# A field-attention tower: the last field's transpose, the middle exponential and the tail in another order

## What was changed

In the front the last field is transposed behind the second unit instead of the first, right ahead of the first chunk, and ScalarE copies it ahead of the second ReLU. In the middle the scores of step 11 are made one unit group later, with those of 12 and 13; the exponentials of the middle stage stand behind the ReLU of unit (14, 0) instead of (14, 1); and VectorE's first sum of parts of step 14 stands behind the fold. The row maximum takes the minimum of the two halves directly, by two operations, without copying the other half first. In the tail VectorE scales the sums of step 14 before the last row maximum; ScalarE scales those of step 15; `spread_row` uses three pairs of banks in turn; and the first two layer-1 matmuls stand behind the last pooling.

```diff
--- before.py
+++ after.py
@@ -41,6 +41,7 @@
 IDX_COLS = GROUP_COL + STEPS
 
 CHUNKS = ((1,), (2,), (3,), (4, 5), (6, 7, 8), (9, 10, 11), (12, 13, 14, 15))
+LAST_TURNED_AT = (0, 1)
 CHUNK_AT = {0: ((1, 0), (3, 1)), 1: ((2, 2),), 2: ((3, 3),), 4: ((1, 4),), 7: ((1, 5),), 10: ((1, 6),)}
 
 
@@ -59,10 +60,10 @@
 EARLY_SETS = sum(1 for of in SETS if of[0] < STAGES[EARLY][1])
 SET_AHEAD_OF_SCORES, SET_BEHIND_SCORES = {(14, 0): 0, (15, 0): 2}, {(14, 1): 1}
 SCORES_AT = {(4, 1): (0, 1, 2), (7, 1): (3, 4, 5), (10, 1): (6, 7, 8), (12, 1): (9, 10),
-             (13, 1): (11,), (14, 0): (12, 13), (15, 0): (14,)}
+             (14, 0): (11, 12, 13), (15, 0): (14,)}
 FULL = (15,)
 EARLY_MAX_AT, EARLY_FOLD_AT = 12, 13
-EXP_AT = {(11, 0): EARLY, (14, 1): MIDDLE, (15, 0): LATE}
+EXP_AT = {(11, 0): EARLY, (14, 0): MIDDLE, (15, 0): LATE}
 WARM_UPS = (10, 2, 0)
 BY_VECTOR = ((15, 1), (15, 2))
 
@@ -184,6 +185,7 @@
         ones_ready = sem("ones_ready")
         pick_ready = sem("pick_ready")
         own_sums_ready = sem("own_sums_ready")
+        last_sums_ready = sem("last_sums_ready")
         sums_done = sem("sums_done")
         inv_ready = sem("inv_ready")
         folded = sem("folded")
@@ -241,16 +243,16 @@
 
         RELS_BY_SCALAR = UNITS * STEPS - 1
 
-        L1_GROUP, SPREAD_GROUPS = (UNITS * STEPS - 3) % X_GROUPS, ((UNITS * STEPS - 1) % X_GROUPS, (UNITS * STEPS - 2) % X_GROUPS)
+        L1_GROUP, SPREAD_GROUPS = (UNITS * STEPS - 3) % X_GROUPS, tuple((UNITS * STEPS - k) % X_GROUPS for k in (1, 2, 3))
 
         def spread_ps(r):
-            return x_ps[:, SPREAD_GROUPS[r % 2], :, :]
+            return x_ps[:, SPREAD_GROUPS[r % X_GROUPS], :, :]
 
         def l1_ps(c):
 
             return (x_ps[:, L1_GROUP, 0, 0:ROWS], x_ps[:, L1_GROUP, 1, 0:ROWS], m_ps[:, 0:ROWS], s_ps[:, 0:ROWS])[c]
 
-        l2_ps = spread_ps(0)[:, 0, 0:H2 // SIDES]
+        l2_ps = spread_ps(1)[:, 0, 0:H2 // SIDES]
         y_ps = m_ps[0:1, 0:ROWS]
 
         EXPS = (2, 4, 6, 7)
@@ -396,7 +398,10 @@
             def spread_sums(g):
 
                 last = SUMMED[g][1]
-                pe.wait_ge(own_sums_ready, last + 1)
+                if last == LAST:
+                    pe.wait_ge(last_sums_ready, 1)
+                else:
+                    pe.wait_ge(own_sums_ready, last + 1)
                 pe.wait_ge(exp_done, EXPS[last])
                 if g == 0:
                     pe.wait_ge(ones_ready, 1)
@@ -453,8 +458,10 @@
                     pe.wait_ge(exp_done, EXPS[LAST])
                     pe.wait_ge(pick_ready, 1)
 
-                if k >= 2:
-                    pe.wait_ge(last_read, k - 1)
+                if k == 2:
+                    pe.wait_ge(pool_read, EARLY_SETS + 1)
+                if k >= X_GROUPS:
+                    pe.wait_ge(last_read, k - X_GROUPS + 1)
                 for h in range(SIDES):
                     s = DUOS * h + a
                     mm = pe.matmul(spread_ps(k)[:, h, 0:HALF], strip(pick, s)[:, s, j, :], strip(exps, s), start=True, stop=True)
@@ -475,7 +482,7 @@
             for n in range(STEPS):
                 for u in range(UNITS):
                     unit(n, u)
-                    if n == 0 and u == 0:
+                    if (n, u) == LAST_TURNED_AT:
                         turn_last()
                     for after, c in CHUNK_AT.get(n, ()):
                         if after == u:
@@ -502,18 +509,17 @@
             for k in range(QUADS):
                 spread_row(k)
                 if k == 1:
-                    keep_warm(x_ps[:, L1_GROUP, 1, :], 1)
-                    pe.wait_ge(pool_read, EARLY_SETS + 1)
-                    for c in range(SIDES):
-                        layer1(c, w1_gnn, gnn_t, True)
+                    keep_warm(s_ps, 1)
             pool_set(EARLY_SETS + 1)
             spread_sums(2)
 
-            pe.wait_ge(last_read, QUADS - 1)
-            keep_warm(l2_ps, 1)
+            pe.wait_ge(last_read, 2)
             for p in range(SIDES):
                 at = slice(ROWS * p, ROWS * (p + 1))
                 pe.matmul(l2_ps[at, :], ident[:, at], head[:, 0, :], start=True, stop=False)
+            pe.wait_ge(last_read, QUADS - 1)
+            for c in range(SIDES):
+                layer1(c, w1_gnn, gnn_t, True)
 
             pe.wait_ge(pool_read, len(SETS))
             layer1(2, w1_gnn, gnn_t, True)
@@ -581,7 +587,7 @@
                                    bias=shift[:, p, c:c + 1], scale=size[:, p, c:c + 1]).then_inc(rel_ready, 1)
 
             def exp_rows(stage):
-                act.wait_ge(max_ready, stage + 1)
+                act.wait_ge(max_ready, SIDES * (stage + 1))
 
                 if stage < 2:
                     act.wait_ge(lines_cleared, stage + 1)
@@ -597,23 +603,33 @@
                                    ).then_inc(exp_done, 1)
 
             def exp_last():
-                act.wait_ge(max_ready, LAST + 1)
+                act.wait_ge(max_ready, SIDES * (LAST + 1))
                 act.activation(exps[:, :], scores_ps(LAST)[:, 0:HALF], ACT.Exp, bias=neg_max[:, LAST:LAST + 1],
                                accum_out=own_sum[:, LAST:LAST + 1]).then_inc(exp_done, 1)
+
+            def take_last_sums():
+
+                m0, m1 = STAGES[LAST]
+                act.wait_ge(exp_done, EXPS[LAST])
+                act.wait_ge(row_of_ready, 1)
+                act.activation(own_sums[:, QUADS * m0:QUADS * m1].rearrange("p (a j) -> p a j", j=PAIR_ROWS),
+                               flat(row_of[:, :], PAIR_ROWS * m0, [[ROWS, P], [STRIP, DUOS], [1, PAIR_ROWS]]),
+                               ACT.Copy, scale=own_sum[:, LAST:LAST + 1]).then_inc(last_sums_ready, 1)
 
             copy_opening(1)
             for n in range(STEPS):
                 for u in range(UNITS):
+                    if (n, u) == LAST_TURNED_AT:
+                        copy_last()
                     if (n, u) not in BY_VECTOR:
                         relu(n, u)
-                    if n == 0 and u == 0:
-                        copy_last()
                     for after, c in CHUNK_AT.get(n, ()):
                         if after == u and c > 0:
                             copy_chunk(c)
                     if (n, u) in EXP_AT:
                         exp_rows(EXP_AT[n, u])
             exp_last()
+            take_last_sums()
 
             for c in range(0, C1, 2):
                 act.wait_ge(layer1_done, c + 1)
@@ -663,9 +679,8 @@
                 dve.wait_ge(own_max_ready, stage + 1)
                 for h in range(SIDES):
                     at, o = ROWS * h, ROWS * (1 - h)
-                    dve.tensor_copy(other_max[at:at + ROWS, k], own_max[o:o + ROWS, k]).then_inc(other_max_ready, 1)
-                dve.wait_ge(other_max_ready, SIDES * (stage + 1))
-                dve.tensor_tensor(neg_max[:, k], own_max[:, k], other_max[:, k], ALU.min).then_inc(max_ready, 1)
+                    dve.tensor_tensor(neg_max[at:at + ROWS, k], own_max[at:at + ROWS, k], own_max[o:o + ROWS, k], ALU.min
+                                      ).then_inc(max_ready, 1)
 
             def fold(stage):
                 dve.wait_ge(exp_done, EXPS[stage])
@@ -793,10 +808,10 @@
             pool_weigh(0)
             row_max(MIDDLE)
             pool_sum(0)
-            add_parts(STAGES[LATE][0], (0,))
             pool_weigh(1)
             fold(MIDDLE)
             pool_sum(1)
+            add_parts(STAGES[LATE][0], (0,))
             add_parts(STAGES[LATE][0], (1,))
             pool_weigh(2)
             take_sums(MIDDLE)
@@ -804,11 +819,10 @@
             relu_last(1)
             relu_last(2)
             fold(LATE)
+            take_sums(LATE)
             pool_sum(2)
             row_max(LAST)
-            take_sums(LATE)
             pool_weigh(EARLY_SETS)
-            take_sums(LAST)
             pool_sum(EARLY_SETS)
             invert_sums(1)
             for k in range(QUADS):
```

## The computation

```python
e = stack([tbl_f[ids[:, f]] for f in range(33)], axis=1)      # 512 x 33 x 128
row, col = triu_indices(33, k=1)                              # 528 pairs
inner = e[:, row] * e[:, col]
fm = relu(einsum('bpd,ad->bpa', inner, attn_W) + attn_b)
scores = einsum('ba,bpa->bp', gnn_feature, fm)
attn = softmax(scores, axis=1)
attn_output = einsum('bp,bpd->bd', attn, inner) * 100.0
h = concatenate([gnn_feature, attn_output, gnn_feature], axis=1)
h = maximum(h @ W_top1 + b_top1, 0); h = maximum(h @ W_top2 + b_top2, 0)
y = h @ W_top3
```

## Where the time went without the edit

| what | before |
|---|---|
| time, median of 3 runs | 97.86 us (97.81 to 97.89) |
| the profiled execution's time | 97.99 us |
| its span, slowest core | 95.9 us (cores 94.1 to 95.9) |
| TensorE busy | 89.4 us (93%) |
| VectorE busy | 81.6 us (85%) |
| ScalarE busy | 58.4 us (61%) |
| GpSimd busy | 38.8 us (40%) |
| share of the chain that ended last | TensorE 73%, VectorE 13%, DMA 5% |
| granted TensorE clock, all cores | 1.0 |

### One profiled run, no edit

One profiled execution on the slowest core, in us unless ns is written; L12 is line 12 of the kernel. 1 busy time (PEld: TensorE's weight loads), 2 busy tenths in 40 slices (PEclk: granted clock), 3 DMA queues, 4 the chain that ended last, 5 costly groups with the idle time before them and its releaser, 6 DMA issues.

```text
span 95.9 us, 1987 instructions; the slowest of 8 cores (94.1 to 95.9 us)
## 1 busy us (share of the span) xinstructions
PE 89.4 (93%) x788; PEld 55.2 (58%) x788; DVE 81.6 (85%) x138; ACT 58.4 (61%) x95; POOL 38.8 (40%) x31
## 2 busy tenths in 40 slices
PE   3989969999999999999999999899999999989981
PEld 3964525556655666556666466556464755365770
DVE  0669399999999999999999699999996869698931
ACT  6003478698993889848898759966672882620020
POOL 2578345897994497993468200230000000000000
PEclk9999999999999999999999999999999999999999
DMA  1211201010201011011101199022400031200000
GB/s 13 37 42 41 55 0 27 7 27 27 55 0 34 0 31 27 0 34 27 31 2 26 9 313 324 5 52 42 58 12 0 0 50 12 26 7 7 0 0 0
DMA packets 4328, 3.50 MB, mean 37 GB/s; under 512 B 2812, under 2 KB 3580, under 8 KB 4320
## 3 DMA queue, kind: packets, MB, share of 16 engines
q1 hardware_dynamic: 3712, 2.20, 10.1%
q0 software_dynamic: 608, 1.18, 4.9%
HBM read 3.01 MB, written 0.35 MB: 35 GB/s over the span
## 4 chain that ended last, share of the span: by engine, by line
PE 73%; DVE 13%; DMA 5%; issue 3%; ACT 2%; another core or an unknown queue 2%; DVEq 0%; ACTq 0%
PE banks L355 51%; PE banks L392 8%; DVE inner L629 7%; PE banks L443 4%; DMA open_rows<-in_table,idx 3%; DMA idx_in<-in_ids 2%; PE banks L460 2%; PE banks L426 2%; PE banks L495 2%; ACT attn_lines L593 1%; PE banks L386 1%; PE banks L529 1%; PE banks L466 1%; ACT rel L580 1%
## 5 line engine op out<-in xcount | busy, mean ns | idle before, releaser
L355 PE MATMUL banks<-inner,params 128*64 128x264 f32 x512 | 60.7, 389 | 1.1 <-DVE inner L629 0.7
L580 ACT ACTIVATE rel<-banks,shift,size 128x528 f32<-128x528 f32 x60 | 47.1, 790 | 17.5 <-PE banks L355 15.1
L355 PEld LDWEIGHTS banks<-inner,params 128*64 128x64 f32 x512 | 35.4, 137 | 23.3 <-issue 3.1
L629 DVE TENSOR_TENSOR inner<-e_t 128x1056 f32<-128x1056 f32 (+1 forms) x36 | 38.9, 1126 | 1.0 <-ACT e_t L558 0.9
L313 POOL DMA_INDIRECT rows<-in_table,idx x16 | 27.9, 1747 | 12.7 <-ACT rel L580 10.9
L646 DVE SCALAR_TENSOR_TENSOR fm<-rel,turn_sign 128x528 f32<-128x528 f32 x30 | 23.0, 801 | 1.3 <-ACT rel L580 1.3
L392 PE MATMUL banks<-fm,diag 128*32 128x264 f32 x120 | 8.1, 392 | 0.1
L466 PE MATMUL banks<-ident 128*128 128x128 f32 x32 | 6.7, 373 | 1.5 <-POOL ident L308 1.5
L466 PEld LDWEIGHTS banks<-ident 128*128 128x128 f32 x32 | 6.0, 277 | 1.9 <-POOL ident L308 1.5
L392 PEld LDWEIGHTS banks<-fm,diag 128*32 128x32 f32 x120 | 3.2, 109 | 3.2 <-issue 1.2
L443 PEld LDWEIGHTS banks<-band,rows 128*128 128x128 f32 x30 | 3.7, 189 | 2.0 <-issue 2.0
(11 more groups left out here) (69 smaller groups left out, 48.3 us busy)
## 6 DMA issues: line engine op xcount, KB each, us to landing
w<-in_W_top SPq DMA_DIRECT2D x1, 768.0 KB, 6.3
w<-in_W_top SPq DMA_DIRECT2D x1, 512.0 KB, 7.2
rows<-in_table,idx POOLq DMA_INDIRECT x16, 3.3
band_scratch<-attn_lines SPq DMA_DIRECT2D x2, 110.2 KB
band<-band_scratch SPq DMA_DIRECT2D x4, 37.1 KB, 2.2
head<-in_head_rows SPq DMA_DIRECT2D x1, 128.0 KB, 8.0
band_scratch<-attn_lines SPq DMA_DIRECT2D x2, 61.2 KB
params<-in_attn_params SPq DMA_DIRECT2D x1, 98.0 KB, 3.6
```

The costliest lines, as they stand in the source:

```text
L355: mm = pe.matmul(x_ps[HALF_P * j:HALF_P * (j + 1), at % X_GROUPS, h, 0:HALF], attn_w_t[:, HALF_P * p:HALF_P * (p + 1)], inner[:, n % SLOTS ...
L580: act.activation(rel[:, n % SLOTS, a, p, :, :], x_ps[:, at % X_GROUPS, :, 0:HALF], ACT.Relu, bias=shift[:, p, c:c + 1], scale=size[:, p, c ...
L629: dve.tensor_tensor(inner[:, n % SLOTS, h, q0:q0 + nq, :].rearrange("p q (i k) -> p q i k", k=HALF_HOPS), flat(e_t[:, :, :], at, [[ROWS * ...
```

## On the chip

The edit saved 1.5% of the run time.

The kernel after took 96.34 us, the kernel before 97.78 us beside it (medians of 20 runs each). The ratio of the compared runs is 0.9848, with a 95% interval of 0.9819 to 0.9876: 1.5% faster, or about 1.5 us. I had forecast 0.7 us.

What follows compares the result with a forecast made beforehand. TensorE was taken to set the time up to the last unit, then a tail over VectorE from the last row maximum; 0.35 + 0.25 + 0.1 = 0.7 us, middle and front zero, gave 97.15 us, range 96.7 to 97.65.

Steps and rivals of the forecast that it cites:

- the tail that I had named: From the last row maximum on, the chain goes over VectorE and back; the change can pay there, 0.7 us in sum.
- The first product starts about 0.35 us earlier: Tail, first last-step product: two scalings off VectorE's path at 0.13 us each, row maximum 0.15 us forward, partly shared.
- The third pair of banks is worth 0.25 us, and the idle time ahead of the last pooling 0.1 us: Tail: third product follows without its gap, 0.25 us start to start; four products back to back save 0.1 us before pooling.
- Middle: I count zero, TensorE does the same matmuls: Middle: exponential ahead of one ReLU delays no bank user, late sum of parts waits as before, same matmuls; zero.
- Front: zero: Front: last field's transpose moves one unit; VectorE's 1.63 us at an unnamed release not visibly shortened; zero, 0.2 us either way.
- The rival I had named, a ReLU held back until TensorE's banks run out: Front or middle: ScalarE's copy or exponential ahead of a ReLU holds banks a full unit; 0.9 us lost, 98.1 us; slower 0.09.

## Review

### Why the prediction was wrong

The kernel became about 1.5 us faster (ratio 0.9848) and I had forecast 0.7 us. The main cause is the tail that I had named: from the last row maximum to the attention output it took 7.09 us before and 6.19 us after, 0.90 us: 0.40 us ahead of the first product of the last step, and 0.50 us between it and the last pooling, where two gaps closed. Another 0.3 us come from TensorE changing less often between kinds of matmul in the middle, and the last 0.3 us lie outside what the profiler sees of a core. Together 0.90 + 0.29 + 0.31 = 1.50 us. What I missed is 0.80 us: 0.05 and 0.15 us in the two terms of the tail, and 0.29 and 0.31 us where I had counted nothing.

- **"The first product starts about 0.35 us earlier": right in size, wrong in its terms.** It starts 0.40 us earlier. I added up VectorE's own operations, 0.13 us for each scaling and a share of the row maximum. But VectorE stood idle for 0.27 us ahead of that product, so its second scaling was not on the path at all. The product waited for TensorE's spread matmul, which came 2.05 us behind the row maximum because a sum matmul and two filler matmuls stood ahead of it and waited for the first scaling; the exponential by itself would have let it go at 1.84 us, as it did with only the scalings moved. With only the row maximum shortened the product came 0.06 us earlier, with only the scalings moved 0.21 us, with both 0.40 us. The exponential's earlier start, 0.18 us, shows in full only when the wait for the scaling is gone. That the wrong terms add up to nearly the right size is luck.
- **"The third pair of banks is worth 0.25 us, and the idle time ahead of the last pooling 0.1 us": too small.** With three pairs of banks for the spread rows and the first two layer-1 matmuls moved back, and nothing else, the stretch from first product to last pooling took 2.52 us in place of 3.02. The first gap was 0.27 us from start to start. The second was 0.22 to 0.23 us and I had read it as 0.1: between the rows it was 0.15 us, and the reading of the accumulator behind each product, 0.08 us, overlaps the next operation when that one is ready. I also gave the first gap to the banks alone. The layer-1 matmuls ahead of the third spread row ended within 0.1 us of the read that freed its banks, so moving them back was needed as well; that is argued from the rows, as no run has one without the other.
- **"Middle: I count zero, TensorE does the same matmuls": this step failed.** It does the same matmuls in other company. Making the scores of step 11 together with those of steps 12 and 13, alone, took 0.3 us out of the stretch from the first chunk's copy to the last row maximum, 72.1 to 71.8 us. In TensorE's chain 56 unit matmuls took 6.53 us in two pieces and 6.38 us in one, and the 24 for the scores 1.62 and 1.48 us. I looked only at who waits, and not at how often TensorE changes its kind of work. The other half of that step was right: the exponential ahead of a ReLU held nothing up, and VectorE's late sum of parts waited 0.85 us for ScalarE as against 0.82 us.
- **"Front: zero": nothing found against it.** Transposing and copying the last field one unit later, alone, measured 1.0019 (0.9968 to 1.0071), and the stretch from the first chunk's copy to the last row maximum took 71.9 to 72.1 us, as against 72.1 before.
- **What no step had: 0.3 us outside the span.** The time of a run was 2.12 us longer than the span of its slowest core before (2.05 to 2.19 over 24 runs) and 1.81 us after (1.76 to 1.87 over 13). The row maximum in two operations, alone, brought it to 1.77 us, the moved scalings alone to 2.04 us; the front, the merged scores and the banks left it at 2.11 to 2.13 us. With four small memsets on VectorE added to the kernel with the shorter row maximum it was 2.11 us, and with the same memsets plus a semaphore and a wait each 1.81 us. So it comes and goes with VectorE's program, but not with the number of its operations. What it is stays open; no trace holds that stretch.

The rival I had named, a ReLU held back until TensorE's banks run out, did not occur.

### What to carry to other kernels

When one engine is the whole chain, add up its pieces by kind: the same matmuls in fewer alternations were shorter here, by 0.14 to 0.15 us for each of two merged pieces. When an operation waits, list all that its releaser waits for; where two waits end within 0.2 us of each other, as here, shortening the one that ends first shows nothing until the other is shortened too. And compare kernels by stretches on single cores as well as by times: here the stretches of the tail repeated to hundredths of a microsecond on nearly all cores while the times of one kernel lay 1 us apart.

### What the runs showed of the hardware

**A part of the time outside the span.** The time of a run less the span of its slowest core lies within 0.15 us for one kernel (2.05 to 2.19, 1.76 to 1.87) and differs by 0.3 us between kernels whose VectorE programs differ by a few small operations. The Trainium skill, page "Runtime: NRT & Kernel Launch", section "The ~15µs preamble/postamble breakdown", tells of a kernel-invariant gap of about 6.2 us between the profile's total and the reported execution time. The quantity here is another one, taken from the slowest core's first to last instruction (1.77 to 2.13 us), and it was not the same for all kernels.

**A release in the front that strikes some cores.** Around 10 us VectorE's copy of the first transposed chunk is released late on some cores, by something that the trace doesn't name (`remote`). The timeline of the core that ended last before, in the front; the DVE row is the copy that waits for this transpose, the ACT row the ReLU of the unit of matmuls ahead of it:

```profile
10.00 0.33 PE L426 MATMUL banks<-ident,rows 128*128 128x128 f32 x1
...
10.59 0.79 ACT L580 ACTIVATE rel<-banks,shift,size 128x528 f32<-128x528 f32 x1 [0.70 <-PE banks L355]
...
12.05 0.29 DVE L761 COPY e_t<-banks 128x128 f32<-128x128 f32 x1 [1.65 <-remote]
```

and of another core in the same execution:

```profile
9.89 0.33 PE L426 MATMUL banks<-ident,rows 128*128 128x128 f32 x1
...
10.01 0.79 ACT L580 ACTIVATE rel<-banks,shift,size 128x528 f32<-128x528 f32 x1 [0.22 <-issue]
...
10.26 0.29 DVE L761 COPY e_t<-banks 128x128 f32<-128x128 f32 x1
```

Program and shapes are the same, each core works on rows of its own, and the copy starts 0.37 us behind the matmul's start on one core and 2.05 us behind it on the other. The ReLU too, which waits for TensorE's unit before, starts 0.59 us behind the matmul's start on the late core and 0.12 us behind it on the other. The Trainium skill, page "Perfetto Trace Analysis", section "Tensor Engine Instruction (MATMUL, LD_WEIGHTS)", says that TensorE's end in a profile is computed from the instruction's size and not observed. The trace agrees as far as it goes: the record shows 0.33 us on both cores, and only the engines that wait for TensorE start late. That TensorE itself was late there is an inference, as the trace puts the copy's release down to no engine of the core. In one job 15 of 24 executions of the kernel before had a slowest core of 95.6 us or more and took 97.75 to 98.05 us, and 9 had none and took 96.88 to 97.20 us; that the release is what divides them is likely and not shown, as only one of them has a trace here. The kernel after still shows it on two cores, and what it is stays open.
